# The shared expert of a mixture-of-experts phase, moved from ahead of the page loop to behind it

### Which function is being tuned?

```python
def _L1_ffn_ref(hidden_states, gate_w, shared_wg, shared_wu, shared_wd, exp_wg, exp_wu, exp_wd):
    ...
    scores = jax.nn.sigmoid(xf @ gate_w.T)
    topk_w, topk_idx = jax.lax.top_k(scores, TOP_K)          # TOP_K = 2, 8 experts
    topk_w = topk_w / (topk_w.sum(axis=-1, keepdims=True) + 1e-20)
    topk_w = topk_w * SCALE
    shared_out = jax.nn.silu(xf @ shared_wg.T) * (xf @ shared_wu.T) @ shared_wd.T
    h = jax.nn.silu(jnp.einsum('td,efd->etf', xf, exp_wg)) * jnp.einsum('td,efd->etf', xf, exp_wu)
    all_out = jnp.einsum('etf,edf->etd', h, exp_wd)
    picked = all_out[topk_idx, jnp.arange(T)[:, None]]
    routed_out = (topk_w[..., None] * picked).sum(axis=1)
    return (shared_out + routed_out).reshape(B, S, D)
...
x = x + 0.5 * _L1_ffn_ref(_layernorm(x, axis=-1), ...)       # phase 3
x = x + _L1_attn_ref(_layernorm(x, axis=-1), ...)            # phase 4
x = x + 0.5 * _L1_ffn_ref(_layernorm(x, axis=-1), ...)       # phase 5
return x
```

### What was edited?

In phase 5 all four shared blocks stand behind the page loop on TensorE, ScalarE and VectorE. VectorE does block 0's shared expert before any result; then a block's results are added between the steps of the next block's shared expert, and the last block's after its own. `combine` waits for the sum of its own block's shared expert in phase 5 too, and the output store of block 0 waits for both, as the others did.

```diff
-        SHARED_BEFORE = {3: 3, 5: 5}
+        SHARED_BEFORE = {3: 3, 5: 4}
...
             hand_out(5)
-            shared_block(5, 0)
             page_loop(5)
-            for b in range(1, NBLK):
+            for b in range(NBLK):
                 shared_block(5, b)
...
             token_pages(5)
-            shared_block(5, 0)
             page_loop(5)
-            for b in range(1, NBLK):
+            for b in range(NBLK):
                 shared_block(5, b)
...
-                if ph == 3:
-                    v.wait_ge(sh_added, b + 1)
+                if ph >= 3:
+                    v.wait_ge(sh_added, 4 * (f - 2) + b + 1)
...
             place(5)
+            page_loop(5)
             shared_block(5, 0)
-            page_loop(5)
-            v.wait_ge(sh_added, 5)
-            combine(5, 0)
             for b in range(1, NBLK):
 
-                def results_of_block(j):
-                    combine(5, b, 2 * j, 2 * j + 2)
-
-                shared_block(5, b, results_of_block)
+                def earlier_results(j):
+                    combine(5, b - 1, 2 * j, 2 * j + 2)
+
+                shared_block(5, b, earlier_results)
+            combine(5, NBLK - 1)
...
                 sp.wait_ge(x_done[5], b + 1)
-                if b > 0:
-                    sp.wait_ge(sh_added, NBLK + b + 1)
+                sp.wait_ge(sh_added, NBLK + b + 1)
```

### Where does the old version spend its time?

How to read it: one execution, slowest core, us unless ns; L and a number is a source line. 1 busy time by engine, 2 the same in 40 slices (tenths; PEclk the granted TensorE clock), 3 DMA queues, 4 the chain that set the end, 5 groups by cost and what they waited for, 6 DMA issues and landing times.

```text
span 1144.5 us, 19003 instructions
## 1 busy us (share of the span) xinstructions
PE 756.9 (66%) x5716; PEld 544.7 (48%) x5716; DVE 667.1 (58%) x1926; ACT 461.6 (40%) x1036; POOL 525.3 (46%) x622
## 2 busy tenths in 40 slices
PE   4436999550777863899962157689952453899746
PEld 3425777440445542677751034356732442566423
DVE  3595888344566448688733566756644536466444
ACT  4445765231444323676521134445512323355311
POOL 2636777417761000777724773074436301443171
PEclk9999999875888975899976577789995575999979
DMA  6515987823231000697773432044222200244241
GB/s 199 159 64 157 302 267 188 120 99 100 85 93 38 19 19 1 200 286 207 182 108 97 119 116 83 1 134 124 86 65 74 65 19 23 85 114 113 70 140 59
DMA packets 78014, 128.14 MB, mean 112 GB/s; under 512 B 11552, under 2 KB 55008, under 8 KB 77920
## 3 DMA queue, kind: packets, MB, share of 16 engines
q0 software_dynamic: 22176, 60.58, 22.0%
q1 hardware_dynamic: 55744, 66.34, 17.5%
HBM read 81.00 MB, written 45.88 MB: 111 GB/s over the span
## 4 chain that ended last, share of the span: by engine, by line
PE 42%; DVE 20%; DMA 13%; POOL 9%; issue 8%; ACT 7%; DVEq 0%; SPq 0%; ACTq 0%; POOLq 0%
POOL ring L1746 8%; DMA ytab_dram<-work 7%; PE gu_ps L594 3%; DMA ring<-rows_dram,x_idx 3%; PE h_ps L606 3%; PE gu_ps L596 3%; PE gu_ps L595 3%; PE xt_ps L453 3%; PE xt_ps L560 3%; PE y_ps L625 3%; DVE work L1258 3%; PE y_ps L627 2%; ACT xn L886 2%; PE y_ps L626 2%; PE gu_ps L427 2%
## 5 line engine op out<-in xcount | busy, mean ns | idle before, releaser
L1746 POOL DMA_INDIRECT ring<-rows_dram,x_idx x270 | 266.1, 986 | 243.8 <-DVE x_idx L1267 114.2
L1746 POOL DMA_INDIRECT ring<-ytab_dram,y_idx x192 | 185.0, 963 | 178.5 <-issue 82.3
L453 PE MATMUL xt_ps<-ident,xn 128*128 128x128 f32 x192 | 45.5, 382 | 185.6 <-ACT xn L886 126.0
L453 PEld LDWEIGHTS xt_ps<-ident,xn 128*128 128x128 f32 x192 | 31.0, 195 | 196.8 <-ACT xn L886 117.1
L1381 DVE SCALAR_TENSOR_TENSOR x<-ring,wk,x 128x256 f32<-128x256 f32 x192 | 85.3, 480 | 67.1 <-DMA ring<-ytab_dram,y_idx 67.0
L1321 DVE TENSOR_TENSOR work<-xt_ps,work 128x512 f16<-128x512 f32 (+1 forms) x174 | 98.9, 569 | 39.8 <-ACT work L946 39.0
L560 PE MATMUL xt_ps<-ident,ring 128*128 128x128 f32 x540 | 99.2, 291 | 23.0 <-DMA ring<-rows_dram,x_idx 21.5
L1339 DVE TENSOR_TENSOR work<-h_ps,work 96x256 f16<-96x256 f32 (+1 forms) x174 | 72.7, 418 | 64.6 <-ACT work L964 64.4
L946 ACT ACTIVATE work<-xt_ps 128x512 f16<-128x512 f32 (+1 forms) x174 | 87.2, 502 | 49.1 <-PE xt_ps L560 42.5
L886 ACT ACTIVATE xn<-x,shift,rstd 128x256 f32<-128x256 f32 x96 | 49.5, 588 | 140.3 <-POOL shift L1741 140.3
L594 PE MATMUL gu_ps<-w_hi,work 128*128 (+1 forms) x384 | 98.6, 257 | 0.0
(11 more groups left out here) (278 smaller groups left out, 1949.3 us busy)
## 6 DMA issues: line engine op xcount, KB each, us to landing
ytab_dram<-work SPq DMA_DIRECT2D x96, 256.0 KB
work<-w_dram SPq DMA_DIRECT2D x32, 320.0 KB, 3.6
ytab_dram<-work SPq DMA_DIRECT2D x78, 128.0 KB
rows_dram<-xn SPq DMA_DIRECT2D x16, 512.0 KB, 3.2
work<-late_dram SPq DMA_DIRECT2D x16, 304.0 KB, 4.8
ring<-rows_dram,x_idx POOLq DMA_INDIRECT x270, 4.2
ring<-ytab_dram,y_idx POOLq DMA_INDIRECT x192, 2.8
x<-x_dram SPq DMA_DIRECT2D x4, 512.0 KB, 6.6
```

The lines of the kernel that those rows point to most:

```text
L453: last = pe.transpose(xt_ps[0][:, o:o + P], xn[:, i % 2, 2 * h + t, hc * P:(hc + 1) * P], ident[:, :])
L1746: pool.indirect_dma_start(ring[:, n % RING, :], None, table, bass.IndirectOffsetOnAxis(idx, 0)).then_inc(landed[n % RING], 16)
```

### How fast was the old version?

| | before |
|---|---|
| median of 3 runs | 1144.43 us |
| the profiled execution's own time | 1146.43 us |
| its span | 1144.5 us |
| TensorE matmul busy | 756.9 us (66%) |
| VectorE busy | 667.1 us (58%) |
| GpSimd busy | 525.3 us (46%) |
| ScalarE busy | 461.6 us (40%) |
| mean granted TensorE clock | 0.846 |
| clock in 960 to 970 us, 970 to 975, 975 to 990 | 0.50, 0.69, 1.00 |
| clock in 1060 to 1080 us, 1080 to 1090, 1090 to 1100, 1110 to 1130 | 1.00, 0.79, 0.50, 1.00 |

### What happened to the run time?

Change in run time: -0.93%.

The changed kernel takes 1132.92 us, median of five runs (1131.27 to 1137.13), against 1143.09 us, median of five runs of the kernel before: a ratio of 0.9907, 95% interval 0.9886 to 0.9928. That is 10.2 us faster.

A forecast was written before the change was run, and what follows sets the result against it. The prediction took a chain across engines, not one engine's throughput, to bound the kernel where the change acts. Its terms, -14.3 - 0.3 + 3.5 = -11.1 us, led from 1144.4 to 1133 us, range 1129 to 1138 us.

The forecast's parts named there:

- The head: Start of phase 5's page loop: without the shared expert of block 0 ahead, 23.1 us should become 8.8, giving back 14.3 us.
- The block behind the loop: Behind phase 5's loop: block 0's shared expert, 15.36 us, fits TensorE's 15.61 us idle stretch almost exactly, about -0.3 us.
- Why the stretch was idle: Behind the loop: TensorE idles 15.61 us because VectorE takes all block 0 results, arriving one gather at a time, before the first shared product.
- The eight results at the end: End of phase 5: the last block's eight results now follow its shared sum, adding about 3.5 us with their handshakes.
- The way to the other side: Behind the loop: results still land too late, the idle stretch stays beside the added block; 4.6 us slower, 1149 us.

### Why the prediction held, and where its account was short

**The main cause.** Behind the loop VectorE used to take the results of block 0 (rows of expert output that GpSimd gathers back one at a time) ahead of the first shared product, and TensorE stood idle for 15.61 us. VectorE's new order takes those results off the path, and block 0's shared expert, which had held up the loop's start, moved into that stretch. Tried apart, the new order with the block still ahead of the loop took 1138.97 us (0.9938 of before), and the move with VectorE still taking block 0's results first took 1142.86 us (0.9977). Both together give 1132.92 us (0.9907). The two gains come close to adding up, and the order's is the larger: from the phase's first gather of rows to the end it takes off 7.17 us without the move and 8.03 us with it, the move 4.03 us without the new order and 4.89 us with it, in single profiles. Without the block's work at all the kernel took 1130.74 us (0.9854).

**The head, forecast at -14.3 us.** This is the stretch from the phase's first gather of rows to the fourth page's transposes. It measured 23.10 to 9.33 us, -13.77. It was read off the same loop in phase 3, which has no shared block ahead of it, and that was a sound yardstick, low clock and empty ring included: 8.84 us there, 8.51 to 9.34 us in the four runs without the block ahead of the loop.

**The block behind the loop, forecast to fit the idle stretch at -0.3 us.** The prediction set one steady shared block, 15.36 us, against the whole of TensorE's wait, 15.61 us. From the first shared matmul to the last block's last down products it took 60.78 us with three blocks (1077.86 to 1138.64) and 59.80 us with four (1066.33 to 1126.13): -0.98. The steady block held (15.37 us, 1110.76 to 1126.13), but the wait did not go as a whole: 1.54 us of it stayed, so 14.07 went. What made up for that is the clock, which the term left out. After 15.61 us without a matmul TensorE was granted 0.50, the lower of its levels at 1.2 GHz. The next twelve down products then took 2.51 us (1098.81 to 1101.32), against 1.30 us at 1.00 in the changed kernel (1073.22 to 1074.52), and the six gate products behind them 2.04 against 1.30 us: 1.95 us in all. That the two misses nearly cancel is luck. The changed kernel has no such stretch, and its clock stays at 1.00 behind the loop. The Trainium skill, "TensorE: Matmul & The Clock Gate", section "What's actually happening", has an idle array at the half rate and a busy one at the full rate; the trace agrees with 0.50 behind the idle stretch and 1.00 in the changed kernel, but in two of the other runs the clock was at 0.50 for 2 and 3 us while matmuls ran one behind another. The term also hides two things in one: the new order by itself shortens the tail (the first shared matmul behind the loop to the end) from 66.64 to 59.78 us, and from there the moved block costs 9.19 us.

**Why the stretch was idle.** The prediction said that VectorE took all eight results of block 0 ahead of the first shared product. The step is right in kind and short in count: twelve results stood ahead of what the first down product needs, since block 1's own first four came in between. The runs give 6.89 us from the first shared matmul to the first down product with none ahead, 10.47 with four, 16.60 with eight and 20.95 with twelve. VectorE does not go around a result that has not landed: before the change the first chunk's last up product was issued at 1080.23 us and its silu was done at 1079.95, and VectorE, idle until 1082.88, took ten results before it ran their product at 1094.72. The Trainium skill, "Perfetto Trace Analysis", section "Per-instruction lifecycle", calls ScalarE, VectorE and GpSimd strict first-in, first-out; the order in this trace agrees.

**The eight results at the end, forecast at +3.5 us.** They put 3.29 us behind the last shared sum (1128.94 to 1132.23). They are the price of spreading results a block late, and the run that took block 0's results at once behind its own shared block had none there: a tail of 67.32 us against 68.97, and a median of 1133.60 us that can't be told from the change's.

**The loop, no term in the sum.** From the fourth page's transposes to the first shared matmul it went from 84.03 to 83.41 us; every run with another head or tail lies between 83.40 and 83.71.

**The way to the other side, forecast at 1149 us.** It supposed that the whole idle stretch would remain beside the added block if results still landed too late. That did not happen: in the changed kernel none of the 32 results has a wait for its gather ahead of it. The nearest case that was run, the block moved and VectorE still taking block 0's results first, gave 1142.86 us. So the price was put too high: the stretch is not a fixed 15.61 us but grows with the results that stand ahead, and with eight in place of twelve the wait was 9.57 us.

Terms of the sum: -13.77 - 0.98 + 3.29 - 0.62 = -12.08 us in one pair of profiles, where -11.1 was forecast; the medians are 10.2 us apart.

### What carries over to other kernels?

When an engine waits for data that arrive one piece at a time, look at what stands behind that wait in its program and is ready already; independent work that is put there costs less than ahead of the next stage's start. Here the block held up the loop by 13.8 us, and behind the loop it cost 9.2 us more than the new order alone; counted together with that order's gain, everything behind the loop grew by only 2.3 us. First see what a new order gives by itself, as it was the larger part here. Count the late pieces ahead of the first thing that another engine needs, over all the steps in between, and price each by the pace of the transfers (1.25 us here), not by its own 0.48 us. A move and a reorder that come together should also be tried apart: here the move alone would have been taken for worthless.

### What did the runs show of the hardware?

Up to the first gather of phase 5's loop the six kernels that were profiled (before, the change and four variants) do the same work in the same order, and yet that gather fell anywhere from 968.46 to 973.59 us after the start. Two profiles laid side by side by their spans would have put this 5 us into the comparison; cut at points inside the phase, the loops of the six runs agree within 0.7 us.

GpSimd's result gathers in phase 5 keep nearly one pace before and after the change: 0.94 to 0.96 us each, a few up to 1.08, with 0.30 us in between wherever no full ring holds them up.

```profile
1069.78 0.95 POOL L1743 DMA_INDIRECT ring<-ytab_dram,y_idx  x1 [0.30 <-issue]
1071.03 0.95 POOL L1743 DMA_INDIRECT ring<-ytab_dram,y_idx  x1 [0.30 <-issue]
1072.28 0.94 POOL L1743 DMA_INDIRECT ring<-ytab_dram,y_idx  x1 [0.30 <-issue]
```

These are the gathers of the changed kernel's second to fourth result; while they come in, its TensorE and VectorE are at block 0's shared expert.

The granted clock can also fall while matmuls run one behind another. Behind the loop it was 0.50 from 1062 to 1064 us in the run with the move alone, whose first shared matmul came at 1060.49, and 0.50 from 1065 to 1068 us in the run without the block, whose first came at 1064.03. The last two pauses ahead of it were 1.0 and 0.7 us in both. The kernel before had the same two pauses, and its clock stayed at 1.00 for the first 5 us of the shared block. What made the difference is not shown; it cost nothing on the path, as VectorE was still waiting for its first result in both runs.
